# A field-interaction tower on one core: two folds side by side on TensorE's column halves, fewer GpSimd products, gathers and transposes later

## The chip, the cores and the metric

The kernel runs on one core of a Trainium2 chip. The metric is device time in microseconds (us). The time before the change is the median of three runs, 1330.49 us (1329.39 to 1330.75).

## The reference, cut to what matters

A batch of 2048 rows has 32 embeddings of 16 numbers each, looked up in 32 tables, and 16 dense numbers. Three interaction layers follow; each multiplies every pair of a field `m` of the input and a row `h` of the layer before, and contracts the pairs with a weight. The sums over the embedding's dimension, 3 x 64 columns, and the dense numbers go through a small three-layer net.

```python
x0 = stack([tbl_f[ids[:, f]] for f in range(32)])            # 2048 x 32 x 16
xk, outs = x0, []
for W in (W0, W1, W2):                                        # 32 x H x 64, H = 32, 64, 64
    xk = relu(einsum('bmd,bhd,mhk->bkd', x0, xk, W))
    outs.append(sum(xk, axis=2))
h = concatenate([*outs, dense_ctx], axis=1)                   # 2048 x 208
h = maximum(h @ W_top1 + b_top1, 0)                           # 512
h = maximum(h @ W_top2 + b_top2, 0)                           # 256
y = h @ W_top3
```

All arithmetic is in float32.

## The kernel before, in words

The batch is cut into 16 blocks of 128 rows, and each block into two steps, so there are 32 steps `s` of 1024 columns (an embedding dimension times a batch row). One layer of one step is a group: layer 0 of a step is one unit, layers 1 and 2 have two units each (`g` = 0, 1, the lower and the upper 32 rows of the layer before). `group_order` writes the order out: (1, t+1), (0, t+2), (2, t) for each round t. The list `UNITS` is followed by every engine.

A unit of layers 1 and 2 has eight tiles. A tile is the elementwise product of a shifted copy of the input (`rot`, tile `j` of 0 to 7, 128 x 1024) with the layer before, four times repeated (`x_rep` in SBUF, `x_ps` in PSUM). Tiles 0 to 5 are made by VectorE (DVE), two in one instruction, into a ring of three slots (`zv`). Tiles 6 and 7 are made by GpSimd (POOL) into a ring of four (`zp`). A unit of layer 0 has five tiles, all from DVE, in three instructions. TensorE (PE) contracts each tile with a 128 x 64 weight (`contract`): two matmuls of 512 columns, one into PSUM partitions 0 to 63 and one into 64 to 127, that is, on the two column halves of the array. ScalarE (ACT) fills `x_ps` and moves finished groups out (`evacuate`, into `x_sb`).

SyncE (SP) issues the loads in one written order: `x_rep` out of `x_sb`, `quad` (layer 0's repeated input) and `rot` out of a scratch buffer `x_rows` in HBM, which itself is written from the transposed embeddings (`write_scratch`). POOL issues 32 gathers for each block, two behind each product (four in the first round). PE transposes a gathered block into `pt` (`transpose`), and ACT copies it out (`copy_x0t`).

The top of a block c: three folds (`top_fold`), one for each layer, which sum over the embedding's dimension with a 128 x 64 matrix of two stacked identities, eight matmuls of 128 columns each into one PSUM bank `top_ps`; ACT takes each fold out (`fold_out`). Then `h1` (eight matmuls), `h2` (eight) and `y` (two). These are put between the units, ahead of a unit's last DVE pair. Each matmul of float32 shows in the profile as two PE records with two weight loads.

In what follows h2 is the row of line 529, which comes once a block, in the unit (2, s, 0) of an odd step.

Of the kernel before, what the change touches and what calls it, by code (L numbers as in the profile page):

```python
# [6 lines left out]
P = 128  # L7
BLOCK = P
# [13 lines left out]
SETS = 3  # L22
# [4 lines left out]
PAIRS = ROT // 2 - 1  # L27
POOL_ROT = (ROT - 2, ROT - 1)
RING, POOL_RING = 3, 4

# [24 lines left out]

def running(per_unit):

    out, n = {}, 0
    for key in UNITS:
        out[key] = n  # L60
        n += per_unit(key[0])
    return out


VEC_OPS = (T0 + 1) // 2
assert VEC_OPS == PAIRS
VEC = running(lambda layer: PAIRS)
POOLED = running(lambda layer: 0 if layer == 0 else len(POOL_ROT))


def vec_done(layer, s):

    return VEC[layer, s, 0 if layer == 0 else HALVES - 1] + PAIRS


def top_order():

    order = []
    for c in range(BLOCKS + 1):
        if c < BLOCKS:  # L80
# [13 lines left out]
def build(nc, dense_t, ids, tables, w0a, w0b, w1, w2, w_top1, b_top1, w_top2, b_top2, w_top3, out):  # L94
# [9 lines left out]
    with ctx:  # L104
# [76 lines left out]
        def _(sp):  # L181
# [30 lines left out]
            def load_x_rep(layer, s, g):  # L212

                sp.wait_ge(evacuated, GROUP[layer - 1, s] + 1)
                if s > 0:
                    sp.wait_ge(zp_ready, POOLED[layer, s - 1, g] + len(POOL_ROT))
# [32 lines left out]
            for s in range(2):  # L249
                for j in range(T0, ROT):  # L250
                    load_rot(s, j)
            load_idx(2)
            load_x_rep(1, 1, 0)
            load_x_rep(1, 1, 1)
            write_scratch(1)
# [40 lines left out]
        def _(pool):  # L296
# [5 lines left out]
            def product(layer, s, g, i):  # L302
                n = POOLED[layer, s, g] + i
                j = POOL_ROT[i]
                if i == 0:
                    pool.wait_ge(x_rep_in[layer - 1][g], 32 * (s + 1))
                if layer == 1 and g == 0:
# [3 lines left out]
                nc.gpsimd.tensor_tensor(out=zp[:, n % POOL_RING, :], in0=rot[s % SETS][:, j, :],  # L311
                                        in1=x_rep[layer - 1][:, g, :], op=ALU.mult).then_inc(zp_ready, 1)

# [16 lines left out]
            for t in range(-1, STEPS):  # L330

                b, f = (t + 5) // 2, (t + 5) % 2 * PART
                more = b < BLOCKS
                if more and f == 0:
                    if b == 2:
# [291 lines left out]
```

## Time and profile before

| | |
|---|---|
| median of three runs | 1330.49 us |
| the profiled execution's own time | 1329.34 us |
| its span, first to last instruction | 1327.2 us |
| PE matmul busy | 1215.1 us, 92% |
| GpSimd busy (without the gap between instructions) | 1100.3 us, 83% |
| DVE busy | 1036.7 us, 78% |
| ACT busy | 272.0 us, 20% |
| mean granted TensorE clock | 0.991 of full speed |
| chain that ended last | PE 63%, POOL 27%, issue 7%, DMA 2% |

The span is 2.1 us shorter than the execution's own time. Busy shares are means over stages with different limits, so the rows below are read stage by stage: the start (to the first h2 at 263.17 us), the blocks that follow, the last two blocks in which no gathers are left, and the tail.

### The profile page before, as it was taken

The numbers are of one execution on the slowest core, as the hardware profiler recorded it, in microseconds if no ns is written. First come the engines' busy times: TensorE is split into PE (matmuls) and PEld (weight loads), VectorE is DVE, ScalarE is ACT, GpSimd is POOL, SyncE is SP. The second block draws the span as 40 slices with busy tenths as digits, with TensorE's granted clock in tenths as the row PEclk, the third lists the DMA queues.
The fourth block names the chain that finished last, engine by engine and source line by source line (L and its number), as shares of the span: only waits on it lengthen the run. The fifth ranks groups of instructions, "written<-read, shape, count | busy, mean of one in ns | idle before, by whom it ended". The sixth has DMA issues, their size and how long they took to land.

```text
span 1327.2 us, 15736 instructions
## 1 busy us (share of the span) xinstructions
PE 1215.1 (92%) x6144; PEld 567.5 (43%) x6144; DVE 1036.7 (78%) x481; ACT 272.0 (20%) x436; POOL 1100.3 (83%) x777
## 2 busy tenths in 40 slices
PE   0257989999999999999999999999999999999998
PEld 0012325454443535354453535445353544445454
DVE  0146897788888888889788888889788888888883
ACT  0001221222122122212222222122222212221211
POOL 7778898888888888998898888888888898955450
PEclk9979999999999999999999999999999999999999
DMA  3656855556675565667656566765555576664410
GB/s 85 185 168 189 245 161 156 158 180 224 210 225 166 172 175 165 199 210 226 193 153 190 160 193 197 226 210 175 169 166 185 181 225 210 193 205 151 152 32 1
DMA packets 116553, 234.48 MB, mean 177 GB/s; under 512 B 20768, under 2 KB 46384, under 8 KB 116480
## 3 DMA queue, kind: packets, MB, share of 16 engines
q1 hardware_dynamic: 100064, 229.26, 53.0%
q0 software_dynamic: 16384, 4.23, 5.4%
q8 instruction: 48, 0.79, 0.2%
q14 instruction: 25, 0.20, 0.1%
q10 hardware_dynamic: 32, 0.01, 0.0%
HBM read 157.91 MB, written 8.40 MB: 125 GB/s over the span
## 4 chain that ended last, share of the span: by engine, by line
PE 63%; POOL 27%; issue 7%; DMA 2%; SPq 1%; ACT 0%; DVE 0%; POOLq 0%; ACTq 0%; DVEq 0%
PE acc L482 53%; POOL zp L311 14%; POOL emb_even L298 8%; PE top_ps L510 5%; POOL emb_odd L298 5%; PE top_ps L529 2%; PE top_ps L519 1%; PE top_ps L521 1%; DMA rot<-x_rows 1%; PE top_ps L536 1%; SPq L208 1%; DMA idx_even<-ids 0%; SPq L219 0%; DMA emb_even<-tbl,idx_even 0%; PE pt L477 0%
## 5 line engine op out<-in xcount | busy, mean ns | idle before, releaser
L363 DVE TENSOR_TENSOR zv<-x_ps,rot 128x2048 f32<-128x2048 f32 (+1 forms) x480 | 1036.2, 2213 | 257.8 <-PE acc L482 209.2
L482 PE MATMUL acc<-zv,w_sb 128*64 128x512 f32 x3072 | 750.9, 598 | 1.2 <-DVE zv L363 1.2
L311 POOL TENSOR_TENSOR zp<-rot,x_rep 128x1024 f32<-128x1024 f32 x256 | 607.4, 2374 | 71.0 <-DMA x_rep<-x_sb 34.1
L482 PEld LDWEIGHTS acc<-zv,w_sb 128*64 128x64 f32 x3072 | 269.8, 137 | 354.1 <-issue 305.9
L482 PE MATMUL acc<-zp,w_sb 128*64 128x512 f32 x1024 | 295.3, 599 | 45.7 <-POOL zp L311 45.6
L298 POOL DMA_INDIRECT emb_even<-tbl,idx_even x256 | 245.8, 960 | 63.4 <-issue 61.1
L298 POOL DMA_INDIRECT emb_odd<-tbl,idx_odd x256 | 245.8, 960 | 61.9 <-issue 60.6
L394 ACT ACTIVATE x_ps<-x_rep 128x1024 f32<-128x1024 f32 x128 | 132.0, 1031 | 456.6 <-DVE zv L363 238.6
L482 PEld LDWEIGHTS acc<-zp,w_sb 128*64 128x64 f32 x1024 | 91.0, 137 | 185.6 <-issue 94.5
L482 PE MATMUL acc<-zv,w 128*64 128x512 f32 x640 | 148.4, 603 | 17.0 <-DVE zv L363 17.0
L400 ACT ACTIVATE x_sb<-acc 128x512 f32<-128x512 f32 x96 | 57.3, 597 | 356.7 <-PE acc L482 356.2
L482 PEld LDWEIGHTS acc<-zv,w 128*64 128x64 f32 x640 | 64.6, 139 | 92.9 <-issue 63.5
L510 PEld LDWEIGHTS top_ps<-x_sb,fold 128*64 128x64 f32 x768 | 86.4, 137 | 28.8 <-issue 27.1
L510 PE MATMUL top_ps<-x_sb,fold 128*64 128x128 f32 x768 | 91.7, 273 | 1.3 <-ACT x_sb L400 1.3
L394 ACT ACTIVATE x_ps<-quad 128x1024 f32<-128x1024 f32 x32 | 32.9, 1029 | 70.7 <-DVE zv L363 50.4
L546 PE MATMUL pt<-ident,emb_even 128*128 128x128 f32 x4 | 1.9, 469 | 42.7 <-DMA emb_even<-tbl,idx_even 42.7
L529 PEld LDWEIGHTS top_ps<-top_h,wt 128*128 128x128 f32 x256 | 29.8, 191 | 13.6 <-issue 12.2
L529 PE MATMUL top_ps<-top_h,wt 128*128 128x128 f32 x256 | 32.8, 281 | 1.2 <-ACT top_h L412 1.2
L412 ACT ACTIVATE top_h<-top_ps,bt 128x128 f32<-128x128 f32 x64 | 18.2, 373 | 8.7 <-PE top_ps L521 8.7
L546 PEld LDWEIGHTS pt<-ident,emb_even 128*128 128x128 f32 x4 | 0.7, 182 | 43.6 <-DMA emb_even<-tbl,idx_even 29.1
L519 PE MATMUL top_ps<-top_z_even,wt 128*128 128x128 f32 x64 | 13.9, 301 | 0.0
L418 ACT ACTIVATE top_h<-top_ps,bt 128x128 f32<-128x128 f32 x32 | 10.0, 364 | 17.5 <-PE top_ps L529 17.4
(29 smaller groups left out, 139.5 us busy)
## 6 DMA issues: line engine op xcount, KB each, us to landing
rot<-x_rows SPq DMA_DIRECT2D x256, 512.0 KB, 9.7
x_rep<-x_sb SPq DMA_DIRECT2D x256, 256.0 KB, 11.0
quad<-x_rows SPq DMA_DIRECT2D x32, 512.0 KB
emb_even<-tbl,idx_even POOLq DMA_INDIRECT x256, 2.4
emb_odd<-tbl,idx_odd POOLq DMA_INDIRECT x256
x_rows<-x0t_odd SPq DMA_DIRECT2D x16, 256.0 KB
x_rows<-x0t_even SPq DMA_DIRECT2D x14, 256.0 KB, 5.0
w_sb<-w SPq DMA_DIRECT2D x2, 512.0 KB, 4.7
```

The lines of the kernel that those rows point to most:

```text
L208: sp.dma_start(rot[s % SETS][:, j, :], x0_rows(s // 2, SHIFT * j, s % 2 * STEP, [[COLS, FIELDS], [COLS, SHIFT], [1, STEP]])).then_inc(rot_ ...
L298: nc.gpsimd.indirect_dma_start(emb[b % 2][:, f, :], None, tables[f], bass.IndirectOffsetOnAxis(ap=idx[b % 2][:, f:f + 1], axis=0)).then_in ...
L311: nc.gpsimd.tensor_tensor(out=zp[:, n % POOL_RING, :], in0=rot[s % SETS][:, j, :], in1=x_rep[layer - 1][:, g, :], op=ALU.mult).then_inc(zp ...
L363: nc.vector.tensor_tensor(out=zv[:, n % RING, 0:tiles, :], in0=bass.AP(x_ps[unit % 2], 0, [[STEP, P], [0, tiles], [1, STEP]]), in1=rot[s % ...
L394: nc.scalar.activation(x_ps[unit % 2][:, :], src, ACT.Copy).then_inc(x_ps_ready, 1)
L400: nc.scalar.activation(xs[layer][s % 2][:, :], acc[GROUP[layer, s] % 2][:, :], ACT.Relu).then_inc(evacuated, 1)
L412: ins = nc.scalar.activation(top_h1[:, t, :], top_ps[:, t, :], ACT.Relu, bias=bt1[:, t:t + 1])
L482: ins = nc.tensor.matmul(acc[bank][HID * ab:HID * ab + HID, :], weights, z[:, ab * BANK:(ab + 1) * BANK], start=first, stop=last)
L510: ins = nc.tensor.matmul(top_ps[rows:rows + HID, layer, :], fold[:, :], xs[layer][h][:, d * BLOCK:(d + 1) * BLOCK], start=(h == 0 and d == ...
L519: nc.tensor.matmul(top_ps[:, t, :], wt1[:, 0, t * P:(t + 1) * P], top_z[c % 2][:, 0, :], start=True, stop=False)
L521: ins = nc.tensor.matmul(top_ps[:, t, :], wt1[0:REST + DIM, 1, t * P:(t + 1) * P], top_z[c % 2][0:REST + DIM, 1, :], start=False, stop=True)
L529: ins = nc.tensor.matmul(top_ps[:, u, :], wt2[:, t, u * P:(u + 1) * P], top_h1[:, t, :], start=(t == 0), stop=(t == TOP1 // P - 1))
```

## The change

The folds of layers 0 and 1 become one step, `top_fold01`: sixteen matmuls that alternate between the lower and the upper half of PSUM partitions, so that the two layers are on the two column halves. One ACT instruction takes both out. The step stands in layer 0's unit of the next even step. The transposes move from unit (1, even s, 0) to layer 0's unit of the odd step behind it, and the copy out to unit (2, odd s, 0).

A function `pool_tiles` says which tiles POOL makes in each unit: none in (1, 0, 0), (1, 0, 1) and (1, 1, 0), one (tile 7) in the other units of steps 0 and 1, and from step 2 on two, save one in the units with g = 1 of layer 2 and of layer 1's odd steps. That is seven products in an even step and six in an odd one, where before there were eight. The tile that POOL gives up is a DVE instruction of its own, of 1024 columns (`vec_ops`). POOL issues four gathers for each unit whatever its products, twelve and four more ahead of its first product. SP loads `x_rep` of layer 1 ahead of `write_scratch`, and `rot` in order of its tiles.

```diff
+def vec_ops(layer, s, g):
+
+    ops = [(0, 2), (2, 2), (4, 1 if layer == 0 else 2)]
+    pooled = len(pool_tiles(layer, s, g))
+    if layer > 0 and pooled < 2:
+        ops.append((6, 2 - pooled))
+    return ops
+
+
+def pool_tiles(layer, s, g):
+
+    if layer == 0 or (layer, s) == (1, 0) or (layer, s, g) == (1, 1, 0):
+        return []
+    if s < 2 or (g == 1 and (layer == 2 or s % 2 == 1)):
+        return [ROT - 1]
+    return [ROT - 2, ROT - 1]
+
+
...
-            order.append(("fold0", c))
         if c > 0:
             order.append(("fold2", c - 1))
         if c < BLOCKS:
-            order.append(("fold1", c))
+            order.append(("fold01", c))
...
             def load_rot(s, j):
-                if s >= SETS and j in POOL_ROT:
-                    sp.wait_ge(zp_ready, POOLED[2, s - SETS, 1] + POOL_ROT.index(j) + 1)
-                elif s >= SETS:
-                    sp.wait_ge(zv_ready, VEC[2, s - SETS, 1] + j // 2 + 1)
+                if s >= SETS:
+                    vec, pooled = READERS[s - SETS, j]
+                    if vec:
+                        sp.wait_ge(zv_ready, vec[-1] + 1)
+                    if pooled:
+                        sp.wait_ge(zp_ready, pooled[-1] + 1)
...
+                if t + 2 < STEPS:
+                    load_x_rep(1, t + 2, 0)
+                    load_x_rep(1, t + 2, 1)
                 if new_block:
                     write_scratch(b)
                     if b + 2 < BLOCKS:
                         sp.wait_ge(gathered[b % 2], gathers(b))
                         load_idx(b + 2)
-                if t + 2 < STEPS:
-                    load_x_rep(1, t + 2, 0)
-                    load_x_rep(1, t + 2, 1)
...
-                    for j in (0, 1, POOL_ROT[0], 2, 3, POOL_ROT[1], 4, 5):
+                    for j in range(ROT):
...
+            n = 0
+            while n < EARLY:
+                next_gather(n)
+                n += 1
+            for layer, s, g in UNITS[UNIT[1, 1, 0]:]:
+                if layer == 0:
+                    continue
+
+                products = len(pool_tiles(layer, s, g))
+                due = n
+                for i in range(products):
+                    product(layer, s, g, i)
+                    due += PER_UNIT // products
+                    while n < min(due, (BLOCKS - 2) * FIELDS):
+                        next_gather(n)
+                        n += 1
+                if products == 0:
+                    for _ in range(PER_UNIT):
+                        next_gather(n)
+                        n += 1
 
...
+            def fold01_out(c):
+                act.wait_ge(top_written, TURN["fold01", c] + 1)
+                nc.scalar.activation(top_z[c % 2][:, 0, :], top_ps[:, 0, :], ACT.Copy).then_inc(top_read, 1)
+
+            def fold2_out(c):
+                act.wait_ge(top_written, TURN["fold2", c] + 1)
+                nc.scalar.activation(top_z[c % 2][0:HID, 1, :], top_ps[0:HID, 2, :], ACT.Copy).then_inc(top_read, 1)
 
...
+                if (layer, s, g) == (1, 0, 1):
+                    copy_x0t(1)
+                if (layer, g) == (2, 0) and s % 2 == 1 and s + 3 < STEPS:
+                    copy_x0t((s + 3) // 2)
...
+            def top_fold01(c):
+
+                pe.wait_ge(evacuated, GROUP[1, 2 * c + 1] + 1)
+                pe.wait_ge(top_read, TURN["fold01", c])
                 for h in range(2):
                     for d in range(GROUP_D):
-                        ins = nc.tensor.matmul(top_ps[rows:rows + HID, layer, :], fold[:, :],
-                                               xs[layer][h][:, d * BLOCK:(d + 1) * BLOCK],
+                        for layer in range(2):
+                            ins = nc.tensor.matmul(top_ps[HID * layer:HID * layer + HID, 0, :], fold[:, :],
+                                                   xs[layer][h][:, d * BLOCK:(d + 1) * BLOCK],
+                                                   start=(h == 0 and d == 0), stop=(h == 1 and d == GROUP_D - 1))
+                ins.then_inc(top_written, 1)
+
...
+                ops, pooled = len(vec_ops(layer, s, g)), len(pool_tiles(layer, s, g))
+                for i in range(ops - 1):
+                    vec_tiles(layer, s, g, i)
+                    if i >= 2 - pooled and pooled > 0 and i - 2 + pooled < pooled:
+                        pool_tile(layer, s, g, i - 2 + pooled)
+                    if (layer, s, g, i) == (1, 0, 1, 1):
+                        transpose(1)
+
+                if layer == 0 and s % 2 == 0 and s >= 2:
+                    if s == 2:
+                        pe.wait_ge(fold_ready, 3)
+                    top_fold01(s // 2 - 1)
+                if layer == 0 and s % 2 == 1 and 3 <= s < STEPS - 1:
+                    transpose((s + 1) // 2)
```

PE's order around the folds of one block before, from the fold of layer 0 (in unit (1, 7, 0)) over a fold of layer 2 to the unit of layer 0 (step 8) and the first rows of layer 2. `zv,w` is layer 0, `zv,w_sb` and `zp,w_sb` are layers 1 and 2.

```order
L510 MATMUL top_ps<-x_sb,fold 64x128 x8
L482 MATMUL acc<-zv,w_sb 64x512 x8
L482 MATMUL acc<-zp,w_sb 64x512 x2
L482 MATMUL acc<-zv,w_sb 64x512 x4
L482 MATMUL acc<-zp,w_sb 64x512 x2
L510 MATMUL top_ps<-x_sb,fold 64x128 x8
L482 MATMUL acc<-zv,w_sb 64x512 x4
L482 MATMUL acc<-zv,w 64x512 x10
L482 MATMUL acc<-zv,w_sb 64x512 x4
L482 MATMUL acc<-zp,w_sb 64x512 x2
L482 MATMUL acc<-zv,w_sb 64x512 x4
L482 MATMUL acc<-zp,w_sb 64x512 x2
```

The fold of layer 1 comes one row behind this piece. The same place of the changed kernel:

```order
L528 MATMUL acc<-zv,w_sb 64x512 x12
L528 MATMUL acc<-zp,w_sb 64x512 x2
L528 MATMUL acc<-zv,w_sb 64x512 x4
L568 MATMUL top_ps<-x_sb,fold 64x128 x8
L528 MATMUL acc<-zv,w_sb 64x512 x2
L528 MATMUL acc<-zv,w 64x512 x8
L558 MATMUL top_ps<-x_sb,fold 64x128 x16
L528 MATMUL acc<-zv,w 64x512 x2
L528 MATMUL acc<-zv,w_sb 64x512 x4
L528 MATMUL acc<-zp,w_sb 64x512 x2
L528 MATMUL acc<-zv,w_sb 64x512 x4
```

The first and the third fold are gone from the units of layers 1 and 2; sixteen matmuls of a fold stand in layer 0's unit, two matmuls ahead of its end, and a unit with one `zp` row has its last tile as two matmuls behind the fold of layer 2.

POOL's order in the two units of layer 2 of step 4 and the beginning of layer 1 of step 6, before:

```order
L311 TENSOR_TENSOR zp<-rot,x_rep 128x1024 [waits zp_used,x2_rep0_in]
L298 DMA emb_even<-tbl,idx_even 128x16 x2
L311 TENSOR_TENSOR zp<-rot,x_rep 128x1024 [waits zp_used]
L298 DMA emb_even<-tbl,idx_even 128x16 x2
L311 TENSOR_TENSOR zp<-rot,x_rep 128x1024 [waits zp_used,x2_rep1_in]
L298 DMA emb_even<-tbl,idx_even 128x16 x2
L311 TENSOR_TENSOR zp<-rot,x_rep 128x1024 [waits zp_used]
L298 DMA emb_even<-tbl,idx_even 128x16 x2
L311 TENSOR_TENSOR zp<-rot,x_rep 128x1024 [waits rot0_6_in,x1_rep0_in,zp_used,idx_odd_in,transposed]
L298 DMA emb_odd<-tbl,idx_odd 128x16 x2
```

The changed kernel at the same place:

```order
L344 TENSOR_TENSOR zp<-rot,x_rep 128x1024 [waits zp_used,x2_rep0_in]
L331 DMA emb_even<-tbl,idx_even 128x16 x2
L344 TENSOR_TENSOR zp<-rot,x_rep 128x1024 [waits zp_used]
L331 DMA emb_even<-tbl,idx_even 128x16 x2
L344 TENSOR_TENSOR zp<-rot,x_rep 128x1024 [waits zp_used,x2_rep1_in]
L331 DMA emb_even<-tbl,idx_even 128x16 x4
L344 TENSOR_TENSOR zp<-rot,x_rep 128x1024 [waits zp_used,rot0_6_in,x1_rep0_in]
L331 DMA emb_even<-tbl,idx_even 128x16 x2
L344 TENSOR_TENSOR zp<-rot,x_rep 128x1024 [waits zp_used,rot0_7_in]
L331 DMA emb_even<-tbl,idx_even 128x16 x2
```

Before, two gathers stand behind every product; now a unit with one product has four behind it, and thirteen products stand among the 32 gathers of a block instead of sixteen.

SP's order in a round that begins a new block, before (lines 194 `write_scratch`, 185 the indices, 219 `x_rep`, 200 `quad`, 208 `rot`):

```order
L194 DMA x_rows<-x0t_even 128x4x128 [waits x0t_ready]
L194 DMA x_rows<-x0t_even 128x4x128
L185 DMA idx_even<-ids 128x32 [waits gathered_even]
L219 DMA x_rep<-x_sb 128x1x512 [waits x_ps_ready,zp_ready,evacuated]
L219 DMA x_rep<-x_sb 128x1x512
L219 DMA x_rep<-x_sb 128x1x512 [waits x_ps_ready,zp_ready,evacuated]
L219 DMA x_rep<-x_sb 128x1x512
L200 DMA quad<-x_rows 128x1x1024 [waits x_ps_ready,scratch_even_written]
L219 DMA x_rep<-x_sb 128x1x512 [waits x_ps_ready,zp_ready,evacuated]
L219 DMA x_rep<-x_sb 128x1x512
L208 DMA rot<-x_rows 128x1x1024 [waits zv_ready] x2
```

The changed kernel (lines 251 `x_rep`, 222 `write_scratch`, 213 the indices, 228 `quad`, 238 `rot`):

```order
L251 DMA x_rep<-x_sb 128x1x512 [waits x_ps_ready,zp_ready,evacuated]
L251 DMA x_rep<-x_sb 128x1x512
L251 DMA x_rep<-x_sb 128x1x512 [waits x_ps_ready,zp_ready,evacuated]
L251 DMA x_rep<-x_sb 128x1x512
L222 DMA x_rows<-x0t_even 128x4x128 [waits x0t_ready]
L222 DMA x_rows<-x0t_even 128x4x128
L213 DMA idx_even<-ids 128x32 [waits gathered_even]
L228 DMA quad<-x_rows 128x1x1024 [waits x_ps_ready,scratch_even_written]
L251 DMA x_rep<-x_sb 128x1x512 [waits x_ps_ready,zp_ready,evacuated]
L251 DMA x_rep<-x_sb 128x1x512
L238 DMA rot<-x_rows 128x1x1024 [waits zv_ready] x7
```

The four `x_rep` loads of layer 1 now stand ahead of the two writes of the scratch buffer, and `quad`, which waits for those writes, comes directly behind them.

## Rows read from the trace of the kernel before

**Rows 1.** Busy time by stretch; columns: stretch, its us, then per engine busy us (instructions).

```profile
57.30:263.17 205.87, 169.59 (x765) 67.91 (x765) 146.69 (x69) 35.62 (x49) 177.21 (x134) 0.94 0.62 187
...
263.17:1103.69 840.52, 825.57 (x4225) 389.22 (x4225) 712.04 (x331) 185.44 (x297) 755.77 (x528) 1.00 0.63 190
1103.69:1178.53 74.84, 74.84 (x385) 35.48 (x385) 64.73 (x31) 16.86 (x27) 59.17 (x37) 1.00 0.64 192
1178.53:1252.63 74.10, 74.10 (x381) 36.03 (x381) 64.73 (x31) 16.27 (x26) 37.76 (x16) 1.00 0.55 186
1252.63:1327.20 74.57, 69.09 (x388) 38.14 (x388) 45.68 (x21) 14.38 (x31) 28.35 (x12) 1.00 0.13 34
```

**Rows 2.** Timeline of POOL in a middle block; columns: start us, us, then the instruction.

```profile
579.54 2.38 POOL L311 TENSOR_TENSOR zp<-rot,x_rep 128x1024 f32<-128x1024 f32 x1
582.08 0.99 POOL L298 DMA_INDIRECT emb_even<-tbl,idx_even  x1 [0.16 <-issue]
583.37 0.95 POOL L298 DMA_INDIRECT emb_even<-tbl,idx_even  x1 [0.30 <-issue]
584.33 2.38 POOL L311 TENSOR_TENSOR zp<-rot,x_rep 128x1024 f32<-128x1024 f32 x1
```

**Rows 3.** Chain of waits, late blocks; columns: start us, us, what, PE records.

```profile
1178.53 1.98 PE top_ps L529 x16
1180.51 7.02 PE acc L482 x32
1187.52 0.53 PE top_ps L536 x4
...
1203.68 1.64 PE top_ps L510 x15
```

**Rows 4.** Weight loads of folds and of h2 by form: ns min/median/max.

```profile
L510 PEld LDWEIGHTS top_ps<-x_sb,fold x48: 137/137/137, 1194.5 to 1218.2; 128*64 128x64 f32 x48
...
L529 PEld LDWEIGHTS top_ps<-top_h,wt x17: 186/192/192, 1178.5 to 1252.6; 128*128 128x128 f32 x17
```

**Rows 5.** Timeline of PE's weight loads, middle block: a contraction, then a fold.

```profile
581.65 0.14 PEld L482 LDWEIGHTS acc<-zv,w_sb 128*64 128x64 f32 x2 [0.29 <-issue]
...
584.22 1.67 PEld L510 LDWEIGHTS top_ps<-x_sb,fold 128*64 128x64 f32 x15 [0.29 <-issue]
```

**Rows 6.** Timeline of DVE, middle block.

```profile
587.97 6.69 DVE L363 TENSOR_TENSOR zv<-x_ps,rot 128x2048 f32<-128x2048 f32 x3 [1.93 <-PE acc L482]
596.59 1.22 DVE L363 TENSOR_TENSOR zv<-x_ps,rot 128x1024 f32<-128x1024 f32 x1 [1.93 <-PE acc L482]
598.30 11.08 DVE L363 TENSOR_TENSOR zv<-x_ps,rot 128x2048 f32<-128x2048 f32 x5 [0.49 <-PE acc L482]
```

**Rows 7.** Timeline of ACT and SP, middle block: evacuation of layer 0, loads behind it.

```profile
562.54 0.60 ACT L400 ACTIVATE x_sb<-acc 128x512 f32<-128x512 f32 x1 [1.74 <-PE acc L482]
...
563.17 3.32 SPq L219 DMA_DIRECT2D x_rep<-x_sb  x4
...
569.52 6.87 SPq L208 DMA_DIRECT2D rot<-x_rows  x8
```

**Rows 8.** Issue to landing: rot, 556 to 634 us; then x_rows, whole span.

```profile
DMA to landing us min/median/max: 6.4/8.5/11.7
...
DMA to landing us min/median/max: 2.5/5.0/7.8
```

**Rows 9.** Timeline of the start, DVE, POOL and SP.

```profile
71.85 8.88 DVE L363 TENSOR_TENSOR zv<-x_ps,rot 128x2048 f32<-128x2048 f32 x4 [0.36 <-ACT x_ps L394]
...
84.33 2.34 POOL L311 TENSOR_TENSOR zp<-rot,x_rep 128x1024 f32<-128x1024 f32 x1 [0.93 <-issue]
...
91.92 2.29 DVE L363 TENSOR_TENSOR zv<-x_ps,rot 128x2048 f32<-128x2048 f32 x1 [11.19 <-PE acc L482]
...
115.44 0.53 SPq L200 DMA_DIRECT2D quad<-x_rows  x1
...
135.70 11.08 DVE L363 TENSOR_TENSOR zv<-x_ps,rot 128x2048 f32<-128x2048 f32 x5 [1.45 <-ACT x_ps L394]
```

More of the change, by code:

```diff
@@ L60, in running, with tile_readers @@
         out[key] = n
-        n += per_unit(key[0])
+        n += len(per_unit(*key))
     return out
[L65 to L68, printed above, removed]
+VEC = running(vec_ops)
+POOLED = running(pool_tiles)
 def vec_done(layer, s):
-    return VEC[layer, s, 0 if layer == 0 else HALVES - 1] + PAIRS
+    key = (layer, s, 0 if layer == 0 else HALVES - 1)
+    return VEC[key] + len(vec_ops(*key))
+def tile_readers(s, j):
+    vec, pooled = [], []
+    for key in UNITS:
+        if key[1] == s:
+            vec += [VEC[key] + i for i, (first, tiles) in enumerate(vec_ops(*key)) if first <= j < first + tiles]
+            pooled += [POOLED[key] + i for i, tile in enumerate(pool_tiles(*key)) if tile == j]
+    return vec, pooled
+READERS = {(s, j): tile_readers(s, j) for s in range(STEPS) for j in range(ROT)}
 def top_order():
@@ L248, in _ @@
             load_x_rep(1, 0, 1)
-            for s in range(2):
-                for j in range(T0, ROT):
-                    load_rot(s, j)
+            for j in range(T0, ROT):
+                load_rot(0, j)
             load_idx(2)
@@ L254, in _ @@
             load_x_rep(1, 1, 1)
+            for j in range(T0, ROT):
+                load_rot(1, j)
             write_scratch(1)
@@ L328, in _ @@
                 gather(1, f, gathered[1])
[L330 to L335, printed above, removed]
-                        pool.wait_ge(first_transposed, FIELD_GROUPS)
-                    else:
-                        pool.wait_ge(transposed, b - 2)
-                    pool.wait_ge(idx_in[b % 2], 16 * loads(b))
-                for layer, s in ((1, t + 1), (2, t)):
-                    if not 0 <= s < STEPS:
-                        continue
-                    for g in range(HALVES):
-                        for i in range(len(POOL_ROT)):
-                            product(layer, s, g, i)
-                            for _ in range((2 if t >= 0 else 4) if more else 0):
-                                gather(b, f, gathered[b % 2])
-                                f += 1
+            n = 0
[17 more added lines that the diff above has]
+                        n += 1
         @block.vector
@@ L354, in product @@
                 unit = UNIT[layer, s, g]
-                tiles = 1 if layer == 0 and 2 * i + 1 == T0 else 2
+                first, tiles = vec_ops(layer, s, g)[i]
                 if i == 0:
                     dve.wait_ge(x_ps_ready, unit + 1)
-                for j in range(2 * i, 2 * i + tiles):
-                    if layer == 0 or (layer == 1 and j == T0):
+                for j in range(first, first + tiles):
+                    if READERS[s, j][0][0] == n:
                         dve.wait_ge(rot_in[s % SETS][j], 16 * (s // SETS + 1))
@@ L364, in product @@
                                         in0=bass.AP(x_ps[unit % 2], 0, [[STEP, P], [0, tiles], [1, STEP]]),
-                                        in1=rot[s % SETS][:, 2 * i:2 * i + tiles, :], op=ALU.mult
+                                        in1=rot[s % SETS][:, first:first + tiles, :], op=ALU.mult
                                         ).then_inc(zv_ready, 1)
@@ L371, in _ @@
             for layer, s, g in UNITS:
-                for i in range(PAIRS):
+                for i in range(len(vec_ops(layer, s, g))):
                     product(layer, s, g, i)
@@ L489, in vec_tiles @@
                 weights = w0 if layer == 0 else wk[layer - 1]
-                tiles = 1 if layer == 0 and 2 * i + 1 == T0 else 2
+                ops = vec_ops(layer, s, g)
+                first, tiles = ops[i]
                 pe.wait_ge(zv_ready, n + 1)
                 for j in range(tiles):
-                    ins = contract(bank, weights[:, ROT * g + 2 * i + j, :], zv[:, n % RING, j, :],
-                                   g == 0 and i == 0 and j == 0,
-                                   g == (0 if layer == 0 else HALVES - 1) and i == PAIRS - 1 and j == tiles - 1)
+                    ins = contract(bank, weights[:, ROT * g + first + j, :], zv[:, n % RING, j, :],
+                                   g == 0 and first + j == 0,
+                                   g == (0 if layer == 0 else HALVES - 1) and i == len(ops) - 1 and j == tiles - 1)
                 ins.then_inc(zv_used, 1)
```

81 lines of the change are left out of this document (35 added, 46 removed).

## The prediction

> **What bounds the kernel now.** I read the mean clock and the page's shares first (PE 92% busy, POOL 83%), then the chain of waits, then the busy time by stretch, since the shares are means. The chain changes its owner: in the middle it runs over POOL's products, near the end over PE alone.
>
> In the middle, POOL is never idle, though the page says 83%: a product takes 2.38 us, two gathers follow, and the next product starts 584.33 − 579.54 = 4.79 us after the first [rows 2]. Sixteen of these are 76.6 us a block. From the first h2 to the twelfth, eleven blocks, the trace has 840.52 us, 76.4 us each, with PE idle for 14.95 us of it [rows 1]. So POOL is the bound there, and PE stands just below: the next block takes 74.84 us with PE busy in all of it, and the one after, with no transposes left, 74.10 [rows 1]. POOL is busy only 59.17 and 37.76 us in them. DVE has 64.73 us of work in each [rows 1].
>
> The start is a stage of its own. The first h2 comes at 263.17 us. DVE runs four products to 80.73, and then stands for 11.19 us, since its ring is full: PE waits for tile 6, and POOL makes that only at 84.33, after the gathers of block 1 [rows 9]. With four gathers between products, and with the loads of block 1 behind it all (`quad` issued at 115.44), DVE begins layer 2 of step 0 at 135.70 [rows 9].
>
> **The change part by part.** Own time and span of the profiled execution are 1329.34 and 1327.2 us; it stands 1.15 us under the median of 1330.49.
>
> *Folds.* A fold is 16 PE records, 1.64 us in the chain for 15 of them, so 1.75 us [rows 3]. A block has three. The new step has 32 records, alternating between the column halves. Do halves run beside each other? The contractions have this very form: two weight loads lie within 0.14 us, the length of one (137 ns [rows 4]), then 0.29 us idle, so a pair of 512-column records on both halves takes 0.43 us, and a tile 0.86 [rows 5]. In a fold alone the loads follow each 0.11 us (1.67 us for 15), under matmuls [rows 5]. If the pair of 128-column records keeps 0.11 us, sixteen pairs are 1.75 us: both folds for the price of one, 1.75 us saved a block. If two weight loads of 64 columns go one after the other, they are like one of 128: those take 192 ns against 137 [rows 4], and h2, with 16 of them, takes 1.98 us in all [rows 3]. So 1.75 to 1.98. What no row shows is 64 PE instructions in 1.75 us; the densest stretch is the fold's own, 32 in 1.75. If that pace were a limit of issue, the step would take 3.5 us and save nothing. I take 1.8, near the contractions' pairs; the bounds of the saving are 0 and 1.75.
>
> The Trainium skill speaks against this edit: "TensorE: Matmul & The Clock Gate", section The mechanism, says that a weight load overlaps running matmuls only where the row group differs. Here all row groups are the same. By that rule each of the step's 16 pairs would pay its load openly, 16 × (0.137 + 0.11) = 4.0 us, worse than two folds at 3.5. The trace disagrees for a single fold, whose loads lie under its matmuls [rows 5]; it stays as part of the first rival.
>
> *PE in a block.* Removing 1.75 (folds) and adding 0.05 to the measured PE-bound block of 74.84 gives 73.1 us. Transposes, h1, h2 and y are the same in number; the difference of the two PE-bound blocks, 0.74 us, is the transposes with what surrounds them [rows 1]. In the new order every one of the thirteen intervals from the first h2 to the fourteenth has transposes.
>
> *POOL.* Thirteen products of 2.38 us are 30.9 us; two gathers cost 4.79 − 2.38 = 2.41 us [rows 2], so 32 cost 38.5. Together 69.4 us a block in place of 76.6: it falls behind PE by 3.7 us and ceases to bind.
>
> *DVE.* Three tiles a block move to it as instructions of 1.22 us [rows 6]: 64.73 + 3.7 = 68.4 us, 4.7 below PE. Five double products in a row take 11.08 us, 2.2 each [rows 6], so a unit with one POOL tile costs DVE 7.9 us, against PE's 6.9. Its cover is the ring of three. I went through the ten units of a block: DVE may start a product when PE is done with the third before it. The least time that PE works between that point and its need of the product is two tiles of the pair, a POOL tile and the single tile, 1.71 + 0.86 + 0.86 = 3.4 us, against 2.2 us of work; likewise at layer 0. At the tightest place DVE stays about 1 us ahead. So nothing is added; if this cover were gone, each of three units a block would cost up to 1 us.
>
> *SP.* In rounds that begin a block, `quad` and `rot` now stand behind the write of the scratch buffer and its landing. From the evacuation at 562.54 us, four `x_rep` are issued by 566.5 [rows 7], i.e. +4.0; two writes, the indices and a landing of 5.0 us (at most 7.8) [rows 8] bring `quad` to about +11, two `x_rep` to +13, and `rot` from there, each 6.87 / 8 = 0.86 us later [rows 7], landing 8.5 (at most 11.7) us after issue [rows 8]: the first two tiles at +23. DVE begins the next layer 0 at 587.97 + 2.2 = 590.2, which is +27.6 [rows 6, 7], some 1 us sooner in the shorter round. Slack 3 to 4 us, so cost nothing; with both landings at their largest it is short by 2 to 3 us.
>
> *The step's own wait.* It needs layer 1's evacuation of the group directly ahead: 0.60 us of ACT [rows 7] while PE has two double products of layer 0, 3.4 us. Hidden.
>
> *The start.* DVE's work from 71.85: 17 double products (three units of four, one of three, one of two) at 2.2 and two single ones, 40 us, to 112. But loads bind: the transposes of block 1 stand behind DVE's sixth product, about 85 us, PE up to 88, copy 0.6, two writes and a landing of 5, so `quad` is issued at 96 instead of 115.44. From `quad` to DVE's layer 2 the trace has 135.70 − 115.44 = 20.3 us [rows 9], for the same loads. So layer 2 starts at 116: 19.7 us won. From there before: 263.17 − 135.70 = 127.5 us to the first h2. After, by DVE: 6 double and 2 single products (15.8), then twice 14 and 3 (34.7; PE needs 35.2 in the second), then PE with 27 tiles, h1 (about 2.1) and the transposes (0.74), 26.0: 111.7 us. PE stands 2 to 3 us behind DVE at the start of it. First h2: 116 + 111.7 + 2.5 = 230 us. POOL must have made 21 products and issued 72 gathers by then, from 83.4: 50 + 87 = 137, so 220. It is a near second. Won at the start: 33 us, with bounds of 20 (only the earlier loads count) and 37.
>
> *Sum.* 230 + 13 × 73.1 + (74.57 − 1.7) = 1253.2 us of span, against 1327.2: 74 us less. The 74.57 is the tail, which also loses a fold [rows 1]. With 2.1 us around the span and 1.15 to the median, 1256.5; I say 1257.
>
> **The rivals.**
> 1. *The halves do not overlap* (issue pace or weight loads). The step then takes 3.5 us; sixteen blocks give back 16 × 1.7 = 27 us: 1284. For: no row has so many PE instructions in that time. Against: the pairs of the contractions.
> 2. *DVE or POOL binds after all*, by 1 to 2 us a block over 14 blocks: 1271 to 1285. For: DVE at 94% of PE, POOL at 95%, in a ring of three. Against: the ledger above.
> 3. *Late layer-0 tiles, the slower side.* The round trip through the scratch buffer now stands ahead of eight `rot` loads once a block. At the largest landings shown it costs 2.5 us × 14 = 35: 1292. It would make the kernel slower than before from 5.3 us a block on (74 / 14), that is if the first `rot` landed 9 us later than I work out; a typical such case, 6 us a block, gives 1341. For: SP is in order, and everything behind it shifts. Against: 3 to 4 us of slack, and DMA is busy only 0.63 of the time [rows 1].
> 4. *The start gains only 20 us*: 1270.
>
> **How the numbers follow.** Forecast, 1249 to 1266: 0.66. Rival 1: 0.10. Rival 2: 0.09. Rival 3: 0.04 up to 1328, 0.02 slower. Rival 4: 0.09. The range of 8 in 10 reaches from 1249 over rivals 4 and part of 2 and 1, to 1281. About 0.2% (2.7 us) is what a measurement can tell from no change: faster 0.97, same 0.01, slower 0.02.
>
> **What would show it.** In the new profile the step has 32 fold records within 1.75 to 2.0 us; 3.5 shows rival 1. POOL's products no longer follow at 4.79 us and it waits for its ring; blocks are 73.1 us from h2 to h2 with PE busy in all of it. PE waiting for DVE's `zv` inside a block shows rival 2, DVE waiting for DMA `rot` or ACT for `quad` rival 3. The first h2 at 230 us tests the start; later than 240 would make that step wrong.

## The result, and the profile after

The changed kernel takes 1247.46 us (median of 4 runs, 1246.43 to 1248.58) where the kernel before takes 1330.62 on the same chip: 83 us less, a ratio of 0.9374 (95% interval 0.9361 to 0.9387). The forecast was 1257 with a range from 1249 to 1281, so the kernel became faster by more than forecast, and the time lies 1.5 us below the range. On a second chip the same kernel took 1250.96 us beside 1332.16, ratio 0.9393 (0.9380 to 0.9406); that time is inside the range.

The page of the changed kernel: the span, the engines' busy shares, the chain by engine, and POOL's products (busy us, mean ns, then idle before and what ended it).

```profile
span 1244.6 us, 15726 instructions
...
PE 1173.0 (94%) x6144; PEld 595.0 (48%) x6144; DVE 1100.1 (88%) x534; ACT 265.1 (21%) x420; POOL 966.7 (78%) x721
...
PE 87%; POOL 5%; DVE 3%; issue 2%; DMA 2%; SPq 1%; ACT 0%; ACTq 0%; POOLq 0%; DVEq 0%
...
L344 POOL TENSOR_TENSOR zp<-rot,x_rep 128x1024 f32<-128x1024 f32 x200 | 475.6, 2381 | 112.2 <-DMA x_rep<-x_sb 100.7
```

The chain of waits is PE's (87%, before 63%), POOL's share in it has gone from 27% to 5%, and of the idle time ahead of POOL's products 100.7 us are now waits for `x_rep`: POOL runs ahead of its work.

The stretches that answer to [rows 1], with the h2 rows (line 587) as their borders; columns as there:

```profile
57.30:226.99 169.69, 159.20 (x765) 64.37 (x765) 160.78 (x80) 34.80 (x47) 142.82 (x117) 0.99 0.71 224
226.99:1099.23 872.24, 872.24 (x4609) 454.85 (x4609) 818.71 (x397) 196.92 (x312) 730.03 (x531) 1.00 0.66 200
1099.23:1171.37 72.14, 72.14 (x381) 37.80 (x381) 67.67 (x34) 15.93 (x25) 30.64 (x13) 1.00 0.61 197
1171.37:1244.60 73.23, 67.51 (x389) 37.23 (x388) 50.40 (x25) 14.02 (x30) 21.18 (x9) 1.00 0.14 35
```

| | forecast, us | measured, us | difference |
|---|---|---|---|
| first h2 | 230 | 226.99 | −3.0 |
| twelve intervals from h2 to h2 | 12 × 73.1 | 872.24, 72.69 each | −5.0 |
| thirteenth interval | 73.1 | 72.14 | −1.0 |
| tail | 72.9 | 73.23 | +0.4 |
| span | 1253.2 | 1244.6 | −8.6 |

Of the 82.6 us by which the span is shorter than before [rows 1], 36.2 lie ahead of the first h2, 40.9 in the eleven blocks that GpSimd bound, 2.15 and 1.96 in the two blocks behind them, and 1.3 in the tail.

One block of the chain, with the fold of layer 2 (line 568), the new step (line 558), the transposes (line 523), and h2; the last row is from the next block, between h1 and h2 (columns: start us, us, what, records):

```profile
1050.81 1.63 PE top_ps L568 x15
1052.44 4.35 PE acc L528 x20
1056.79 1.69 PE top_ps L558 x30
1058.48 26.72 PE acc L528 x124
...
1087.18 5.30 PE acc L528 x24
1092.48 0.59 PE pt L523 x4
1093.07 6.16 PE acc L528 x28
1099.23 1.98 PE top_ps L587 x16
...
1159.87 11.51 PE acc L528 x52
```

The first 30 records of the step take 1.69 us in the chain, where one fold of half as many takes 1.63 for 15: two folds for the price of one. POOL's products are gone from the chain. In the last row 52 contraction records take 11.51 us; with the transposes between them it is 5.30 + 6.16 = 11.46 for the same 52.

### The profile page after: what moved, and what is told of

Read it like the earlier page. It is cut to its first block, busy times and chain, and to the rows that moved or that the text cites. A ratio compares the mean times of both kernels' runs of the same rounds, so it can differ in the third digit from the quotient of the medians.

```text
span 1244.6 us, 15726 instructions
## 1 busy us (share of the span) xinstructions
PE 1173.0 (94%) x6144; PEld 595.0 (48%) x6144; DVE 1100.1 (88%) x534; ACT 265.1 (21%) x420; POOL 966.7 (78%) x721
## 4 chain that ended last, share of the span: by engine, by line
PE 87%; POOL 5%; DVE 3%; issue 2%; DMA 2%; SPq 1%; ACT 0%; ACTq 0%; POOLq 0%; DVEq 0%
PE acc L528 76%; DVE zv L408 3%; POOL emb_even L331 3%; PE top_ps L587 3%; POOL emb_odd L331 2%; PE top_ps L568 2%; PE top_ps L558 2%; PE top_ps L577 1%; PE top_ps L579 1%; DMA x_rep<-x_sb 1%; PE top_ps L594 1%; PE pt L523 1%; DMA emb_odd<-tbl,idx_odd 0%; SPq L238 0%; DMA x_rows<-x0t_odd 0%
## 5 line engine op out<-in xcount | busy, mean ns | idle before, releaser
L408 DVE TENSOR_TENSOR zv<-x_ps,rot 128x2048 f32<-128x2048 f32 (+1 forms) x533 | 1099.6, 2120 | 112.8 <-PE acc L528 61.3
L528 PE MATMUL acc<-zv,w_sb 128*64 128x512 f32 x3296 | 776.7, 594 | 3.6 <-DVE zv L408 3.4
L344 POOL TENSOR_TENSOR zp<-rot,x_rep 128x1024 f32<-128x1024 f32 x200 | 475.6, 2381 | 112.2 <-DMA x_rep<-x_sb 100.7
L528 PEld LDWEIGHTS acc<-zv,w_sb 128*64 128x64 f32 x3296 | 321.8, 137 | 362.2 <-issue 229.3
L528 PE MATMUL acc<-zp,w_sb 128*64 128x512 f32 x800 | 221.9, 592 | 2.0 <-POOL zp L344 2.0
L528 PE MATMUL acc<-zv,w 128*64 128x512 f32 x640 | 156.8, 607 | 16.9 <-DVE zv L408 16.9
L528 PEld LDWEIGHTS acc<-zp,w_sb 128*64 128x64 f32 x800 | 84.6, 137 | 89.5 <-issue 52.4
L558 PEld LDWEIGHTS top_ps<-x_sb,fold 128*64 128x64 f32 x512 | 32.9, 136 | 5.8 <-issue 1.2
L568 PEld LDWEIGHTS top_ps<-x_sb,fold 128*64 128x64 f32 x256 | 28.8, 137 | 10.5 <-issue 8.7
L558 PE MATMUL top_ps<-x_sb,fold 128*64 128x128 f32 x512 | 33.0, 273 | 0.3 <-issue 0.3
L568 PE MATMUL top_ps<-x_sb,fold 128*64 128x128 f32 x256 | 30.6, 273 | 1.6 <-ACT x_sb L445 1.6
L459 ACT ACTIVATE top_h<-top_ps,bt 128x128 f32<-128x128 f32 x64 | 18.2, 373 | 8.7 <-PE top_ps L579 8.7
```

The source lines that it names most:

```text
L408: nc.vector.tensor_tensor(out=zv[:, n % RING, 0:tiles, :], in0=bass.AP(x_ps[unit % 2], 0, [[STEP, P], [0, tiles], [1, STEP]]), in1=rot[s % ...
L459: ins = nc.scalar.activation(top_h1[:, t, :], top_ps[:, t, :], ACT.Relu, bias=bt1[:, t:t + 1])
L528: ins = nc.tensor.matmul(acc[bank][HID * ab:HID * ab + HID, :], weights, z[:, ab * BANK:(ab + 1) * BANK], start=first, stop=last)
L558: ins = nc.tensor.matmul(top_ps[HID * layer:HID * layer + HID, 0, :], fold[:, :], xs[layer][h][:, d * BLOCK:(d + 1) * BLOCK], start=(h == ...
L568: ins = nc.tensor.matmul(top_ps[0:HID, 2, :], fold[:, :], xs[2][h][:, d * BLOCK:(d + 1) * BLOCK], start=(h == 0 and d == 0), stop=(h == 1 ...
```

## The experiments

Blocks are given as the interval from one h2 to the next. They are the finest measure here: where PE or DVE is the bound they repeat to 0.01 us within one profile (one block of 72.65 among the twelve of 72.34 in one kernel below is the exception), and the changed kernel shows the same 72.69 on two chips. Where POOL is the bound they alternate, as said below. The span does depend on the chip: the same start reached the first h2 at 226.99 us on the first chip, at 231.45 on another.

**Serial folds.** One loop moved outward:

```diff
-                for h in range(2):
-                    for d in range(GROUP_D):
-                        for layer in range(2):
+                for layer in range(2):
+                    for h in range(2):
+                        for d in range(GROUP_D):
```

> The changed kernel with the same 16 fold matmuls in the same place, but all eight of layer 0 first and then all eight of layer 1, so that neighbours are on the same column half. Theory (a pair on both halves takes the time of one, 1.75 us for the step): the step takes 3.5 us, a block from h2 to h2 goes from 72.69 to 74.4 us, and the time from 1247.5 to about 1275 us. Rival (the gain of the change is from fewer GpSimd products alone, and the folds have slack around them): less than 5 us slower.

Measured: 1270.14 us, ratio 0.9521 (0.9500 to 0.9542), blocks of 74.05 us. The step in the chain of this kernel, with its neighbours:

```profile
1146.26 4.40 PE acc L528 x20
1150.65 2.79 PE top_ps L558 x29
1153.44 0.11 PE acc L528
1153.55 0.22 PE top_ps L558 x2
1153.77 26.61 PE acc L528 x123
```

From 1150.65 to 1153.77 the step takes 3.12 us. Interleaving is thus worth 74.05 − 72.69 = 1.36 us a block: the halves do run beside each other, and neither weight loads nor issue hold 64 PE instructions back. The changed kernel itself was not run on this chip; the kernel with the transposes first in layer 0 (below) took 1252.64 us on it, 17.5 less than this one, so the rival of less than 5 us is out. The theory's size was off, 1.36 for 1.75. Even in this order the step is shorter than two separate folds of 1.75; that the second fold begins on the free half while the first still runs would explain it, but is only argued.

**Eight GpSimd tiles again, from step 2 on.** `pool_tiles` without its second rule:

```diff
-    if s < 2 or (g == 1 and (layer == 2 or s % 2 == 1)):
+    if s < 2:
         return [ROT - 1]
```

> The changed kernel with two GpSimd tiles in every unit of layers 1 and 2 from step 2 on (eight a step, not six or seven). Theory (GpSimd at 4.785 us for a product and two gathers is the bound of the middle): blocks go back to 76.6 us while there are gathers, time about 1290 us. Rival (DVE's relief of 3.7 us a block or PE's shorter block gives something back): blocks between 73 and 75.5 us.

Measured: 1297.20 us, ratio 0.9724 (0.9700 to 0.9748). Nine blocks of this kernel in one stretch (columns as in [rows 1]):

```profile
309.94:999.23 689.29, 666.35 (x3457) 329.85 (x3457) 583.53 (x271) 147.46 (x234) 619.73 (x432) 0.99 0.63 189
```

689.29 / 9 = 76.59 us a block, the pace of sixteen products at 4.79 us (76.6) [rows 2], with PE idle 2.5 us in each. This is a mean: from h2 to h2 most of these blocks take 78.2 and 75.0 us in turn, while POOL goes on without a pause. In the kernel before, all but the first lie at 76.5 to 76.6; why they alternate here stays open. All that PE was spared in folds is idle time here. The theory holds for the blocks; the time is 7 us above its "about 1290".

**Eight everywhere, and from the first unit.**

```diff
-    if layer == 0 or (layer, s) == (1, 0) or (layer, s, g) == (1, 1, 0):
+    if layer == 0:
         return []
-    if s < 2 or (g == 1 and (layer == 2 or s % 2 == 1)):
-        return [ROT - 1]
     return [ROT - 2, ROT - 1]
...
-EARLY, PER_UNIT = 12, 4
+EARLY, PER_UNIT = 0, 4
```

(POOL's loop then begins at unit (1, 0, 0).)

> The changed kernel with eight GpSimd tiles in every step from the first on; what is left of the change is the fold step, the moved transposes and the loads' order. Theory (GpSimd is the bound, so what PE saves in folds is idle time): about 1318 us, a gain of 1 us or less in each GpSimd-bound block and the fold's only at the end. Rival (the folds are worth 1.75 us in each block by themselves): about 1302 us.

Measured: 1325.20 us, ratio 0.9939 (0.9921 to 0.9957). Nine blocks, and the one without gathers:

```profile
337.31:1026.66 689.35, 667.41 (x3457) 332.08 (x3457) 583.48 (x271) 147.65 (x234) 619.72 (x432) 0.99 0.64 189
1178.29:1250.44 72.15, 72.15 (x381) 38.07 (x381) 64.19 (x31) 15.86 (x25) 37.72 (x16) 1.00 0.64 199
```

This kernel is 8.5 us faster than the one before on its chip (1333.67). Blocks stay at 76.59 us in the mean, and only where POOL is free do they fall, to 72.15. The first h2 is at 259.08 us. It is not quite the kernel before with the fold step, the moved transposes and SP's new order alone: POOL's first products have two gathers behind them where before they had four, so the last gather stands at 1164.6 us instead of 1147.9, and POOL binds one block more (76.6 us, 74.84 before). The theory gave 1318, too low by 7; 3 of these are the chip, and the lengthened block makes 1.8. Where the rest lies is not shown.

**POOL tiles from the first unit, but six or seven a step.** `pool_tiles` without its rules for steps 0 and 1, and EARLY = 0; POOL's loop again begins at unit (1, 0, 0):

> The changed kernel with GpSimd tiles from the first unit on (seven or six a step as later) and the gathers of block 2 only behind them. Theory (the start is held by the first GpSimd product at 84 us, and by all loads behind it): the first h2 moves from 227 us to about 250, the time is 20 to 25 us longer. Rival (the start gained by the earlier loads and transposes alone, which this kernel keeps): less than 8 us longer.

Measured: 1269.50 us, ratio 0.9521 (0.9497 to 0.9545), first h2 at 249.95 us, blocks of 72.69. DVE and SP at the start:

```profile
74.72 8.88 DVE L408 TENSOR_TENSOR zv<-x_ps,rot 128x2048 f32<-128x2048 f32 x4 [0.83 <-ACT x_ps L439]
90.58 2.29 DVE L408 TENSOR_TENSOR zv<-x_ps,rot 128x2048 f32<-128x2048 f32 x1 [6.98 <-PE acc L528]
```

```profile
112.23 0.52 SPq L228 DMA_DIRECT2D quad<-x_rows  x1
```

As before the change [rows 9], DVE makes four products and stands until 90.6, here for 6.98 us; `quad` follows at 112.23 instead of 92.27. On this chip the kernel with the early rule (and four ring slots, below) has its first h2 at 229.29. So 20.7 us of the start come from the tiles that POOL does not make in the first units, together with the gathers that this moves ahead; the two were not separated. From 259.08 to 249.95, another 9, come from fewer products behind them. The theory holds.

**One POOL tile in each unit.** `return [ROT - 1]` for all units that have any:

> The changed kernel with one GpSimd tile in every unit of layers 1 and 2 that has any (four a step, not six or seven), so that DVE makes seven. Theory (DVE has 68.4 us of work against PE's 72.7; five more single tiles of 1.22 us a block make it the bound): blocks of about 74.5 to 75.5 us, time 1275 to 1285 us. Rival (PE stays the bound, the ring absorbs it): 72.7 us and 1248.

Measured: 1280.93 us, ratio 0.9616 (0.9599 to 0.9634), blocks of 74.67 us. Busy time of 800 us in the middle, and PE's wait for DVE (us in all, times, longest):

```profile
300.00:1100.00 800.00, 791.67 (x4128) 347.20 (x4126) 787.11 (x407) 175.29 (x279) 526.97 (x426) 1.00 0.65 194
```

```profile
PEld acc L526 <- DVE zv L406: 145.7, 236, 3.4
```

DVE is busy for 787 of 800 us and is the bound, as the theory had it. Its work, counted as 64.73 + 8 × 1.22 = 74.5, was right to 0.2 us. Thirteen products a block lie between the two bounds: at sixteen POOL binds (76.6), at eight DVE (74.7), at thirteen PE (72.7).

**Transposes first in layer 0.** To find where the 0.4 us a block beyond the forecast come from:

```diff
+                if layer == 0 and s % 2 == 1 and 3 <= s < STEPS - 1:
+                    transpose((s + 1) // 2)
                 for i in range(ops - 1):
                     vec_tiles(layer, s, g, i)
```

(and removed behind the loop)

> The changed kernel with the transposes at the beginning of layer 0's unit, ahead of its first product, instead of ahead of its last. Theory (the fold step or the transposes between layer 0's last two products give DVE time to refill its ring; without them PE waits about 0.17 us for layer 2's first product): each block has one such wait, 72.69 becomes 72.87 us, the time 2 to 3 us longer. Rival (the 0.36 us a block beyond the saved fold come from less draining between kinds of matmuls): no change in the block.

Measured: blocks of 72.89 us, 1252.64 us (ratio 0.9393, 0.9376 to 0.9409, on another chip than the first measurement). The block is 0.20 us longer by the place of four matmuls alone. The theory holds for the block; for the time there is no run of the changed kernel on this chip.

**Four ring slots in the kernel before.** RING = 4; to make room, the mirror weights share memory with h1's output.

> The kernel before with four slots in DVE's ring instead of three (the mirror weights lie in memory that h1's output uses later). Theory (PE waits 0.17 us for DVE at layer 2's first product, twice a block, for want of a free slot): the PE-bound blocks near the end go from 74.84 and 74.10 us to 74.5 and 73.75; the blocks in the middle stay at 76.55 since GpSimd binds them. Rival (drains between kinds of matmuls): 74.84 and 74.10 stay.

Measured: 1334.73 us in one run beside 1334.99; one run settles nothing about the time, and the blocks carry the argument. The PE-bound blocks went from 74.84 and 74.10 to 74.27 and 73.53 us, 0.57 each, where 0.36 was expected. The two stretches of 52 contraction records that hold a unit of layer 0, in the block without transposes, and the row behind the fold that follows the first; before, then with four slots:

```profile
1205.31 11.47 PE acc L482 x52
...
1218.54 20.60 PE acc L482 x95
...
1241.12 11.51 PE acc L482 x52
```

```profile
1211.52 11.22 PE acc L482 x52
...
1224.37 20.60 PE acc L482 x95
...
1246.95 11.31 PE acc L482 x52
```

From the first stretch's start to the row behind the fold it is 13.23 us before and 12.85 with four slots; the second stretch goes from 11.51 to 11.31. Together 0.58, the two waits of the block. The blocks in the middle did not shorten (76.63 to 76.71 for eight of them, then 78.25, 75.03 and 78.26, the same alternation as with eight products above, its reason open). They show no gain from the fourth slot where POOL binds.

**Four ring slots in the changed kernel.**

> The changed kernel with four slots in DVE's ring. Theory (fold step and transposes already cover the wait in all blocks but the last, which has no transposes): blocks stay at 72.69 us, the last one gains 0.19, the time is within 1 us of 1247.5. Rival (the ring still costs something at the units in which DVE makes seven tiles): up to 5 us faster.

Measured: 1248.46 us (1247.55 to 1250.44), ratio 0.9365 (0.9347 to 0.9382); blocks of 72.69, unchanged, and 71.94 for the one without transposes, which had 72.14. Its chain for those 52 records:

```profile
1133.44 26.72 PE acc L528 x124
...
1162.14 11.31 PE acc L528 x52
```

11.51 has become 11.31. The theory holds for the blocks: in the others the wait was already covered. The time, 1 us above 1247.5, comes from another chip and says little.

**Transposes next to h1, with four slots and with three.**

```diff
+                    elif s % 2 == 0 and s >= 2:
+                        if s < STEPS - 2:
+                            transpose(s // 2 + 1)
+                        if s >= 4:
+                            top_h1_mm((s - 4) // 2)
```

> The changed kernel with four slots in DVE's ring and the transposes directly ahead of h1 in unit (1, even s, 1), next to matmuls of the same 128 columns. Theory: one change of matmul width less a block, about 0.15 us, and with four slots the wait at layer 2's first product does not come back: blocks of 72.5 us, time 1245 us. Rival (three slots' worth of cover is needed all the same): 1247.5 or above.

Measured: 1243.67 us beside 1248.46 for the kernel with four slots alone on the same chip; blocks of 72.34 us (one of the twelve 72.65), less than the 72.5 expected. The transposes cost 72.34 − 71.94 = 0.40 us here and 72.69 − 71.94 = 0.75 in layer 0's unit. Then, all on one further chip:

> The changed kernel as it is, on the same chip as the two runs behind it, as their measure: blocks of 72.69 us.

> The changed kernel, ring of three, with the transposes directly ahead of h1. Theory (two matters add up: next to h1 the transposes cost 0.39 us instead of 0.75, and without them in layer 0's odd unit PE waits 0.2 us for DVE): blocks of 72.53 us, 2 us less in all. Rival (the fourth slot makes all of the gain): 72.69 or more. Other rival (the place makes all of it): 72.34.

> Four slots in DVE's ring and the transposes directly ahead of h1, again, beside the changed kernel on one chip: blocks of 72.34 us and 4 to 5 us less than the changed kernel. Rival (the difference seen before was that of chips): no difference in time.

| kernel, one chip | us (lowest to highest) | ratio to before | block |
|---|---|---|---|
| changed | 1250.96 (1249.59 to 1252.45) | 0.9393 (0.9380 to 0.9406) | 72.69 |
| transposes at h1, three slots | 1249.80 (1246.09 to 1250.75) | 0.9373 (0.9360 to 0.9386) | 72.54 |
| transposes at h1, four slots | 1244.43 (1243.80 to 1246.14) | 0.9344 (0.9331 to 0.9357) | 72.34 |

With three slots the two effects add up as expected: −0.35 for the place, +0.20 for the wait that comes back. In time that step alone can't be told from the changed kernel for certain. With four slots the median is 6.5 us below the changed kernel's, and all five runs lie below all five of that one; beside the kernel with three slots one run each overlaps (1246.14 and 1246.09). Twelve blocks at 0.35 and one at 0.2 explain 4.4 of it; in the two profiles, which are 6.1 us apart, the first h2, at 229.72 and 231.45, has the rest.

## Why the prediction was wrong, point by point

**What binds a block: right.** POOL in the middle, PE next, DVE with room: each was shown by the runs at sixteen, thirteen and eight products.

**Folds: the mechanism right, the size a little off.** Both folds take the time of one. With the ring's wait out of both kernels (four slots) the blocks are 74.27 and 72.69 us, so the folds are worth 1.58 us, where I had 1.70; the blocks without transposes, 73.53 and 71.94, give 1.59. The Trainium skill's rule ("TensorE: Matmul & The Clock Gate", The mechanism), by which a weight load overlaps running matmuls only where row groups differ, is not what this trace shows: all 32 loads of the step lie in the same row groups, and its first 30 records pass in 1.69 us. The same section also lets a load into the background weight buffer go ahead; the trace does not say where a load goes, so it can't tell whether that is the reason.

**The PE-bound block taken as PE's pure work: the step that failed.** The forecast takes 1.75 off "the measured PE-bound block of 74.84" and adds 0.05, since PE was "busy in all of it", and says of DVE's cover in the changed kernel, the time that PE works between a free slot and its need of the product, that it is at least 3.4 us, "likewise at layer 0". The kernel before got no such count at all, so the sum had no term for a wait in the old block that the change could take away. Layer 0 has no POOL tile. In the kernel before, from the end of its first pair PE needs 1.71 + 0.86 = 2.57 us to layer 2's first product, and DVE's product alone takes 2.29, which leaves 0.28 us for the signals from PE to DVE and back; the waits below show that this is not enough. The kernel before, DVE's product and PE's weight loads at that place:

```profile
560.04 4.49 DVE L363 TENSOR_TENSOR zv<-x_ps,rot 128x2048 f32<-128x2048 f32 x2 [0.49 <-PE acc L482]
...
561.47 0.14 PEld L482 LDWEIGHTS acc<-zv,w 128*64 128x64 f32 x2 [0.29 <-issue]
562.45 0.23 PEld L482 LDWEIGHTS acc<-zv,w_sb 128*64 128x64 f32 x4 [0.83 <-issue]
```

The same load with four slots, in the block without transposes:

```profile
1252.52 0.14 PEld L482 LDWEIGHTS acc<-zv,w_sb 128*64 128x64 f32 x2 [0.29 <-issue]
```

Loads follow each other after 0.28 or 0.29 us of idle time, but before the change the first load of layer 2 has 0.83 ahead of it. The profile calls this "issue" and names no wait; that it is the wait for the product that began at 560.04 is shown by the fourth slot, with which the gap is 0.29, and by the transposes put first in layer 0, with which 0.83 comes back (at 1171.99 us of that run). Not all of the gap is lost time, since loads run ahead of their matmuls (with four slots the load is at 1252.52, the next matmul at 1252.94): the two waits of a block made 0.38 and 0.20 us, 0.57 together. The change puts the fold step and the transposes exactly between layer 0's last two products, and both waits vanish. The gain a block is 1.58 + 0.57 = 2.15 = 74.84 − 72.69; I had 1.74. Over twelve blocks these are 5.0 of the 8.6 us. The busy row hides such a wait: PE was "busy" for 74.84 of 74.84 us with 0.57 of waiting in it. The Trainium skill ("Perfetto Trace Analysis", Tensor Engine Instruction) says that the profiler estimates a matmul's end from the instruction's size. The trace agrees.

**The count of transposes: wrong.** I gave all thirteen intervals one. The last set, for block 15, stands ahead of the thirteenth h2, so the thirteenth interval has none: −0.75 for the transposes and, since nothing covers its odd layer 0, +0.20 for the wait; 72.14.

**SP's round trip: right.** SP in a round that begins a block, changed kernel:

```profile
513.25 3.27 SPq L251 DMA_DIRECT2D x_rep<-x_sb  x4
516.56 2.97 SPq L222 DMA_DIRECT2D x_rows<-x0t_odd  x2
519.58 0.91 SPq L213 DMA_DIRECT2D idx_odd<-ids  x1
522.64 0.53 SPq L228 DMA_DIRECT2D quad<-x_rows  x1
523.28 1.19 SPq L251 DMA_DIRECT2D x_rep<-x_sb  x2
524.52 8.24 SPq L238 DMA_DIRECT2D rot<-x_rows  x8
```

The evacuation began 0.6 us before the first of these, at 512.63; `quad` is issued 10 us behind it (11 forecast) and the first `rot` at 12 (13 forecast). DVE waits for no `rot` in the whole stretch of blocks. Rival 3 did not come.

**The start: the mechanism right, 3 us too long.** The start of the changed kernel, DVE first and then SP:

```profile
71.79 36.39 DVE L408 TENSOR_TENSOR zv<-x_ps,rot 128x2048 f32<-128x2048 f32 x17 [0.37 <-ACT x_ps L439]
108.58 3.42 DVE L408 TENSOR_TENSOR zv<-x_ps,rot 128x2048 f32<-128x2048 f32 x2 [0.40 <-PE acc L528]
112.60 34.38 DVE L408 TENSOR_TENSOR zv<-x_ps,rot 128x2048 f32<-128x2048 f32 x17 [0.60 <-ACT x_ps L439]
```

```profile
89.02 0.93 SPq L222 DMA_DIRECT2D x_rows<-x0t_odd  x2
92.27 0.53 SPq L228 DMA_DIRECT2D quad<-x_rows  x1
```

The transposes ended at 88.3 us, as forecast, but the two writes were issued in 0.93 us and landed within 2.3, not 5.0, so `quad` went out at 92.3 instead of 96. From there to layer 2 it took 20.3 us, as forecast: behind `quad` stand the `rot` loads and the `x_rep` for which ACT waits until 111.53, and DVE for ACT. The loads bind here by little, for DVE's own work ends at 112.00 and it waits 0.60 us for them. From layer 2 to the first h2 it took 114.4 us, 114.2 forecast. On the other chip `quad` went out at 96.28, and loads came later (DVE waited for `rot` twice more):

```profile
79.54 2.29 DVE L408 TENSOR_TENSOR zv<-x_ps,rot 128x2048 f32<-128x2048 f32 x1 [0.59 <-DMA rot<-x_rows]
82.62 33.12 DVE L408 TENSOR_TENSOR zv<-x_ps,rot 128x2048 f32<-128x2048 f32 x16 [0.79 <-DMA rot<-x_rows]
117.04 10.02 DVE L408 TENSOR_TENSOR zv<-x_ps,rot 128x2048 f32<-128x2048 f32 x5 [1.29 <-ACT x_ps L439]
```

There DVE reached layer 2 at 117.04 and PE the first h2 at 231.45. So the forecast of 230 lies between the starts measured on the two chips, and of 3 us at the start little more can be said.

**The range** reached 8 us below the sum, but the bounds given with the terms carry only 4 of it, from the start (37 us won instead of 33), and under 1 from the folds. It took DVE's cover as settled to "about 1 us" and allowed it only to cost. A term for what the old block might have waited would have covered the 5 us in the blocks.

## What to carry to other kernels

Where three engines lie as near each other as here (72.7 us of PE, 68.2 of DVE and, as an estimate from [rows 2], 69.4 of GpSimd in a block), count what a shift of work does to each: here sixteen, thirteen and eight products a block gave three different bounds, and the fold's saving was worth nothing in a block until POOL was relieved. A PE-bound stretch is not yet PE's pure work: look at the idle time ahead of the weight loads, not at the matmuls' busy time, at each place where the consumer is quicker than the producer, and compare it with a place of the same matmul forms, since a change of form shows such a gap too (below). A ring one slot deeper is the test. Small work (folds, transposes) belongs just there, or, if the ring has a slot to spare, beside other matmuls of its own width.

## What the runs showed of the hardware that was not expected

- Four transposes of 128 columns cost 0.75 us between contractions on the two column halves, and 0.40 us directly ahead of h1, which has their width: 0.35 us for going to another tiling of the array and back. The Trainium skill ("TensorEngine Tiling (Array Packing)", Key Properties) says that a change of the tiling mode drains the engine. The runs fit that and give the price, but no row shows the drain itself. It fits too that in the changed kernel each group of matmuls that is 128 columns wide has 0.8 us of idle time ahead of its first weight load, and a fold, 64 columns wide as the contractions are, 0.3 (us in all, times, longest):

```profile
PEld top_ps L587 <- issue: 12.2, 15, 0.8
PEld pt L523 <- issue: 11.4, 14, 0.8
...
PEld top_ps L568 <- issue: 8.7, 30, 0.3
```

- Sixteen fold matmuls take 1.76 us when they alternate between column halves (from 3.12 and the difference of the blocks) and 3.12 us when eight of one half come before eight of the other.
- Chips differ: the kernel before has medians from 1330.6 to 1335.0 us on four of them. Between the two profiles of the changed kernel, on two chips, 4.4 of the 4.5 us in the span lie ahead of layer 2 of step 0 (112.60 and 117.04 us), where loads are waited for.
